# Other PSUM banks for scores, transposes and ffn products in the attention of blocks 2 to 7

## The diff under test

Blocks 0 and 1 stay as they were. From block 2 on each head's scores get two banks of pS (head 0 at column 0, head 1 at column 1024), and the wait between the heads is not made. The transposes of head 1 leave bank 3 of pS for bank 1 of pR; those of head 0 stay in bank 2 of pR. Between the first scores and the last `av` of such a block, groups of `w2` get bank 0 of pR alone, where they took banks 0 and 1 in turn. Where a group's last piece falls into a unit, no more fill is put out in that unit; the pieces that are due come in the next one.

```diff
-S0 = (0, 896)
@@ attn_pieces
     def spread(u, share):
-        nonlocal k
+        nonlocal k, shut
+        if shut == u and u < 16 + LAST - 1:
+            return
         upto = int(len(fill) * min(1.0, (u + share) / SPAN) + 1e-6)
-        for p in fill[k:upto]:
-            first.product(out, p)
-        k = max(k, upto)
+        while k < upto:
+            first.product(out, fill[k])
+            k += 1
+            if n > 1 and u < 16 + LAST - 1 and fill[k - 1][3] == NPC - 1:
+                shut = u
+                return
@@ _number
+            if k in ("sc", "av"):
+                inside = k == "sc" and p[1] > 1 or inside and p[2] < 15
...
-                    r = next(x for x in banks if x < 2 and x not in opened)
+                    r = next(x for x in banks if x < (1 if inside else 2) and x not in opened)
@@ banks
-        self.pT = [ps[:, 1024:1536].bitcast(BF16), self.pS[:, 1536:2048].bitcast(BF16)]
...
-    def score(self, hd, c):
-        return self.pS[:, S0[hd] + 128 * c:S0[hd] + 128 * c + 128]
+    def score(self, n, hd, c, w=1):
+        o = (0, 896 if n < 2 else 1024)[hd] + 128 * c
+        return self.pS[:, o:o + 128 * w]
+
+    def turned(self, n, hd):
+        return self.ring[2].bitcast(BF16) if hd == 0 else (self.sbank(3) if n < 2 else self.ring[1]).bitcast(BF16)
@@ pe: sc
-                        if (hd, c) == (1, 0) and before + own > 4:
+                        if (hd, c) == (1, 0) and n < 2 and before + own > 4:
                             e.wait_ge(S["s_far"], n_far)
...
-                        if (hd, c) == (0, 4):
+                        if n < 2 and (hd, c) == (0, 4):
                             ins.then_inc(S["s_far"], 1)
@@ pe: tp, hd == 1
                     n_tp = U + 1
+                    if n > 1:
+                        if u == 0 and free[1]:
+                            e.wait_ge(S[free[1][0]], free[1][1])
+                        free[1] = ("pt_b", U + 1)
```

More of the change, by code:

```diff
@@ L203, in attn_pieces @@
 def attn_pieces(n, fill=(), norm=(), then=(), lead=0):
-    out, k, kn = [], 0, 0
+    out, k, kn, shut = [], 0, 0, None
     first = FirstSteps()
@@ L369, in _number @@
         self.HAP = {}
-        attn = False
+        attn = inside = False
         banks, opened = [0, 1, 2, 3, 4], set()
@@ L726, in pe @@
                         kslot, o = (1 - n % 2, 128 * (t + c)) if c < before else (n % 2, 128 * (c - before))
-                        ins = e.matmul(self.score(hd, c), self.QT[h, BT * g + 128 * t:BT * g + 128 * (t + 1)],
+                        ins = e.matmul(self.score(n, hd, c), self.QT[h, BT * g + 128 * t:BT * g + 128 * (t + 1)],
                                        self.kt(g, kslot, o, o + 128)[h, :], start=True, stop=True)
-                        if (hd, c) == (0, 4):
+                        if n < 2 and (hd, c) == (0, 4):
                             ins.then_inc(S["s_far"], 1)
@@ L746, in pe @@
                     n_tp = U + 1
+                    if n > 1:
+                        if u == 0 and free[1]:
+                            e.wait_ge(S[free[1][0]], free[1][1])
+                        free[1] = ("pt_b", U + 1)
                 for c in range(w // 128):
                     o = w * hd + 128 * c
-                    ins = e.transpose(self.pT[hd][:, 128 * c:128 * (c + 1)], self.P[U % 3][:, o:o + 128],
+                    ins = e.transpose(self.turned(n, hd)[:, 128 * c:128 * (c + 1)], self.P[U % 3][:, o:o + 128],
                                       self.EYE[:])
@@ L946, in act @@
                 e.wait_ge(S["filled"], F[("tp",) + p[1:]])
-                e.copy(self.PT[:, o:o + w], self.pT[hd][:, 0:w]).then_inc(S["pt_b" if hd else "pt_a"], 1)
+                e.copy(self.PT[:, o:o + w], self.turned(n, hd)[:, 0:w]).then_inc(S["pt_b" if hd else "pt_a"], 1)
             elif k == "ot":
@@ L1155, in dve @@
                     e.wait_ge(S["p_exp"], 2 * U - 1 + hd)
-                e.tensor_tensor_reduce(self.MS[hd][:, 0:w], self.pS[:, S0[hd]:S0[hd] + w],
+                e.tensor_tensor_reduce(self.MS[hd][:, 0:w], self.score(n, hd, 0, w // 128),
                                        self.MASK[:, 640 - w:640], 1.0, 3.0e38,
@@ L1174, in dve @@
                 e.wait_ge(S["filled"], F[("tp",) + p[1:]])
-                e.tensor_copy(self.PT[:, o:o + w], self.pT[hd][:, 0:w]).then_inc(S["pt_b" if hd else "pt_a"], 1)
+                e.tensor_copy(self.PT[:, o:o + w], self.turned(n, hd)[:, 0:w]).then_inc(S["pt_b" if hd else "pt_a"], 1)
             elif k == "wo":
```

## What the kernel has to compute

```python
# x: (8, 2048, 1024)
x = layernorm(x + q * cumsum(k * v) * sigmoid(x @ Wg))      # stage A
for l in range(2):                                          # DEPTH
    q, k, v = split(shift_token(x) @ wqkv[l])               # 8 heads of 64
    q, k = rotary_xpos(l2norm(q) * qs, l2norm(k) * ks)
    # token i sees its own window of 512 and the one before, i - 512 <= j <= i
    x = x + local_attention(q, k, v) @ wo[l]
    h = layernorm(shift_token(x)) @ w1[l]                   # to 2 * 2730
    a, g = split(h)
    x = x + (a * gelu(g)) @ w2[l]                           # back to 1024
x = layernorm(x0 + x)                                       # x0: stage A's result
```

## Where the time went without the edit

| | |
|---|---|
| time, median of 3 runs | 1697.64 us (1696.86 to 1697.92) |
| the profiled execution | 1697.38 us, span 1695.8 us |
| spans of the eight cores | 1690.8 to 1695.8 us |
| granted TensorE clock, share of full | 0.989 to 0.993 |
| busy: PE, DVE, ACT, POOL | 95%, 59%, 47%, 22% |
| chain that ended last, share of PE | 82% |
| PE busy in 680 to 740 us (attention of block 3) | 57.57 of 60 us |
| DVE busy in the same stretch | 51.92 of 60 us |

### Its profile

The page is one execution under the profiler, slowest core; times in us unless marked ns, Lnnn a source line. Parts: engine busy times, 40 slices in busy tenths (PEclk is TensorE's granted clock), DMA queues, the critical chain, the costliest instruction groups (busy, mean ns, idle before and its releaser), DMA issues.

```text
span 1695.8 us, 32180 instructions; the slowest of 8 cores (1690.8 to 1695.8 us)
## 1 busy us (share of the span) xinstructions
PE 1613.3 (95%) x9820; PEld 762.9 (45%) x9820; DVE 998.4 (59%) x1947; ACT 791.8 (47%) x1455; POOL 381.1 (22%) x499
## 2 busy tenths in 40 slices
PE   6998988899999999999999999999999999999995
PEld 2443443444445544554444445544454445444442
DVE  2457776795659444853474448535765677575333
ACT  2455664684456325652453256424563457332211
POOL 3331350352005200430032004300330025000000
PEclk9999999999999999999999999999999999999997
DMA  9960000534755774898668746775566836799991
GB/s 147 167 106 26 14 26 26 88 51 74 111 87 100 123 120 77 135 146 127 100 106 129 122 73 118 115 124 77 107 118 121 165 62 115 125 173 171 162 173 55
DMA packets 40178, 180.71 MB, mean 107 GB/s; under 512 B 4176, under 2 KB 12624, under 8 KB 27344
## 3 DMA queue, kind: packets, MB, share of 16 engines
q0 software_dynamic: 28656, 157.30, 58.3%
q1 hardware_dynamic: 11360, 21.36, 4.1%
HBM read 323.34 MB, written 12.58 MB: 198 GB/s over the span
## 4 chain that ended last, share of the span: by engine, by line
PE 82%; DVE 6%; issue 5%; ACT 4%; DMA 1%; POOL 1%; DVEq 1%; ACTq 0%; POOLq 0%
PE pR L799 19%; PE pS L799 16%; PE pR L816 15%; PE pR L607 9%; PE pS L669 5%; PE pR L785 3%; PE pR L702 3%; PE pS L727 3%; PE pO L772 2%; PE pR L749 2%; PE pS L749 2%; DMA XT<-xT 1%; ACT PROT L937 1%; DVE ROT L1157 1%; PE pS L683 1%
## 5 line engine op out<-in xcount | busy, mean ns | idle before, releaser
L816 PE MATMUL pR<-WA 128*128 128x512 bf16 (+1 forms) x1408 | 358.2, 380 | 0.6 <-issue 0.5
L799 PE MATMUL pR<-HN,WA 128*128 128x512 bf16 (+1 forms) x1488 | 342.8, 379 | 0.0
L799 PE MATMUL pS<-HN,WA 128*128 128x512 bf16 (+1 forms) x1264 | 294.9, 379 | 0.0
L607 PE MATMUL pR<-XT,WA 128*128 128x512 bf16 x1024 | 239.8, 389 | 23.2 <-DMA XT<-xT 13.3
L937 ACT ACTIVATE PROT<-ROT,NM 128x640 bf16<-128x640 f32 (+4 forms) x256 | 193.5, 757 | 110.6 <-DVE NM L1157 100.1
L1329 POOL TENSOR_SCALAR PROT<-PROT,RC 128x640 bf16<-128x640 bf16 (+4 forms) x256 | 208.8, 827 | 159.9 <-DVE RC L1167 157.8
L799 PEld LDWEIGHTS pR<-HN,WA 128*128 128x128 bf16 (+1 forms) x1488 | 146.7, 99 | 174.0 <-issue 1.6
L1157 DVE CUSTOM_DVE_ANT_0 ROT<-pS,MASK 128x640 f32<-128x640 f32 (+4 forms) x256 | 186.3, 730 | 27.2 <-PE pS L727 16.9
L816 PEld LDWEIGHTS pR<-WA 128*128 128x128 bf16 (+1 forms) x1408 | 125.9, 97 | 164.0 <-issue 33.1
L799 PEld LDWEIGHTS pS<-HN,WA 128*128 128x128 bf16 (+1 forms) x1264 | 123.4, 98 | 147.9
L962 ACT ACTIVATE GT<-pS,VEC 128x512 bf16<-128x512 f32 x86 | 59.3, 689 | 233.9 <-PE pS L799 233.9
(11 more groups left out here) (102 smaller groups left out, 1911.9 us busy)
## 6 DMA issues: line engine op xcount, KB each, us to landing
WA<-w_i POOLq DMA_DIRECT2D x80, 1024.0 KB, 9.9
WA<-w_i POOLq DMA_DIRECT2D x64, 704.0 KB, 8.4
outT<-SB SPq DMA_DIRECT2D x32, 256.0 KB, 7.1
WA<-wa POOLq DMA_DIRECT2D x7, 1024.0 KB, 44.9
WQKV<-wqkv_i POOLq DMA_DIRECT2D x6, 1024.0 KB, 48.9
WA<-w_i POOLq DMA_DIRECT2D x8, 768.0 KB, 8.7
TAB<-rope SPq DMA_DIRECT2D x8, 512.0 KB, 4.6
x1h<-XT SPq DMA_DIRECT2D x4, 1024.0 KB, 4.8
```

The costliest lines, as they stand in the source:

```text
L607: ins = e.matmul(bank, self.WA[:, w0 + 128 * j:w0 + 128 * (j + 1)], self.x(j, b), start=(j == 0), stop=(j == DJ - 1))
L799: ins = e.matmul(bank[0:wd, :], self.slot(i)[:, w0 + 128 * j:w0 + 128 * j + wd], self.HN[:, BT * j:BT * (j + 1)], start=(j == 0), stop=(j ...
L816: ins = e.matmul(self.ring[r], self.slot(i)[0:kk, 128 * pc:128 * (pc + 1)], self.hg(pc)[0:kk, :], start=(pc == 0), stop=(pc == NPC - 1))
```

## Measured

The edit cost 2.2% of the run time.

The changed kernel took 1735.67 us (median of 4) beside 1697.25 us before: ratio 1.022, 95% interval 1.020 to 1.024. The loss is 38 us by the medians and 37 by the ratio, well outside the range that was forecast.

What follows compares the result with a forecast made beforehand. TensorE was taken as the bound engine: 1697.6 - 10.8 (removed wait) + 23.5 (standing time) = 1710, taken as 1709 us since some standing may cover VectorE lag paid anyhow; range 1696 to 1719.

Steps and rivals of the forecast that it cites:

- the wait that it named: Attention of blocks 2 to 7: a sole bank's next fill group waits for VectorE's evacuation, behind both score passes and norm step.
- the stop of the fill: Units 4, 8, 11, 15: 3, 6, 2, 5 pieces pushed out; TensorE stands 0.75, 1.3, 0.5, 1.6 us.
- standing time: TensorE in attention of blocks 2 to 7: about 4.2 us a block, 21 in five, perhaps 2.5 in block 4; 23.5 us.
- come back later at full cost: Fill pieces pushed out of units where a group ends: they return at full cost, so the idle time is not refilled.
- the removed wait: Scores in five blocks: ten products take 0.385 us instead of 0.52, 0.135 less in 80 units, 10.8 us off TensorE.
- The rival that was named: Fill bank in attention: evacuations end before TensorE returns, only the removed wait counts, 1687 us; faster was given chance 0.2.

## Looking back

### Why the prediction was wrong

The prediction was 1709 us, from 1696 to 1719; measured were 1735.7. The direction was right, and so was the wait that it named: the changed kernel waits 24.5 us for the evacuation of its only fill bank inside an attention. The main cause of the loss of 37 us is that wait, direct and through the clock: the sole bank, added to a kernel that only had the stop of the fill, took the time from 1706.0 to 1739.6 us, 32 us by their ratios to the kernel before.

**The step that failed: the sum had no term for TensorE's clock.** The prediction added up standing time and said that the deferred pieces "come back later at full cost"; it took that cost at full clock. The kernel before never left 2.4 GHz in the attentions of blocks 2 to 7. After the change the granted clock went to 1.2 GHz at the new waits, those of 2.1 to 2.5 us in block 4 and, on some cores, many of 0.8 to 1.3 us in the other blocks: 27.6 us per core in the mean, which cost about 13.8. That this was the clock and not more waiting was tried: six products of no use in place of standing brought the changed kernel from 1735.7 to 1722.9 us (10 us by the ratios), with 3.8 us at half clock, while the fill resumed no earlier. The Trainium skill, in "TensorE: Matmul & The Clock Gate", Part 1, has the clock of the array set by how busy TensorE has recently been, with 1.2 GHz the idle state. The trace agrees: 0.99 while it stood 2.13 us, then 0.50, with twelve products in 4.32 us and not 2.75.

The clock is not the whole miss. Without its 13.8 us the kernel would still stand at about 1721 us, above the range; two terms of the sum were off as well.

**The standing time: right in the five full blocks, too small in block 4.** The prediction had 4.2 us of standing time for each block with a full window, 21 in five, and 2.5 for block 4, the first of the second layer, which has no block before it: 23.5 in all, less 10.8 for the removed wait, so 12.7 net. In the mean of the cores TensorE's idle time in the five full attentions rose by 22.4 us, although the forecast left out one wait a block (0.32 us, behind a group that ends in the first unit). In block 4 it rose by 6.9. Block 4 lost 11.4 us, of which 4.5 were clock, so 6.9 where 2.5 had been set.

Block 4 was an estimate without rows of its own. In it VectorE's norm step on HN, 0.46 us as a rule, took 1.87 us, and the evacuation stood behind it, so the bank came 2.13 us late. The kernel before already had this step at 1.88 us, while GpSimd issued a DMA and scaled (882.32 to 884.29):

```profile
882.56 1.88 DVE L1110 TENSOR_SCALAR HN<-HN,VEC 128x512 bf16<-128x512 bf16 x1
884.37 0.74 DVE L1232 SCALAR_TENSOR_TENSOR XT<-pR,VEC,XT 128x512 bf16<-128x512 f32 x1
...
882.32 0.58 POOL L1281 DMA_DIRECT2D WA<-w_i  x1 [0.45 <-issue]
882.94 1.35 POOL L1329 TENSOR_SCALAR PROT<-PROT,RC 128x512 bf16<-128x512 bf16 x2
```

No one waited for it there, since the other bank was free. With the norm step put behind the evacuation, and nothing else changed, the kernel took 1709.8 us, two thirds of the loss less; the step itself was shorter there too (1.20 us).

**The removed wait between the heads' scores: the size was right on the scores, and about half of it was given back.** The prediction took ten score products from 0.52 to 0.385 us, 10.8 us over 80 units. The trace has 0.39 us, plain units of 2.74 us where they took 2.88, and 10.6 us less busy time of the scores (66.6 to 56.0). But against a kernel with scores and transposes in their old banks and all else as changed (1739.6 us), the changed kernel is only about 4 us faster, 6.1 us with the clock's share taken off. Where TensorE waits for VectorE's evacuation anyway, earlier scores lengthen that wait: it was 22.0 us with the old scores and 24.5 with the new.

The five full blocks lost 3.0 us each with the clock's share taken off, and not the 2.0 of the sum. Their standing time was as forecast; the time in which TensorE was not idle fell by 7.2 us in all, with the clock's share off, and not by 10.8. The stop of the fill alone, added to the kernel before (1706.0 us), raised that time by 3.0 us in these blocks, beside 5.5 us of idle time. The sum had no term for the 3.0 us; why groups cut short cost TensorE busy time too was not tried.

**The rival that was named,** evacuations done before TensorE is back, 1687 us, did not come about; even with the norm step behind the evacuation 11 to 14 us of waits stayed.

**The stop of the fill** (no more products in a unit in which a group ends) was treated in the prediction as the place where the cost arises. It is the smaller evil: without it the changed kernel took 1786.0 us, with waits of mostly 2 to 3 us, 3.9 at most, and 85.8 us at half clock.

What stays open: the gain of two score banks per head with two fill banks kept. With both transposes in banks of their own, PSUM's eight banks are then one too few, so this wasn't tried.

### What to carry to other kernels

Before a second bank is given up, look up in the trace how long after a group's last product its evacuation ends, with all that stands ahead of it in the reading engine's order; what is off the critical path today, a slow step included, becomes the wait. Where TensorE is nearly always busy, price a new wait twice: its length, and the products behind it at half clock, which here came on some cores at waits of 0.8 us already. If one bank must do, put its evacuation first in the reader's order: here that was worth 25 us.

### What the runs showed of the hardware

- The granted clock fell to half at waits of 0.8 to 2.5 us in a kernel whose TensorE was 94% busy. It did not fall at each of them: in block 3 the slowest core stood up to 1.07 us for its bank and stayed at 1.00, while three others with nearly the same waits fell twice. The cores of one run differ: the same program spent 23.9 us in these attentions at half clock on four cores, 30.7 on three and 34.1 on one.
- One form of VectorE instruction, HN<-HN,VEC on 128x512 bf16, took 0.385 to 1.88 us. Its three slow steps in block 4 measured the same in the kernel before, the changed one and the three others that kept VectorE's order and the stop (0.81, 1.86 to 1.89 and 1.16 us); with the norm step behind the evacuation they took 0.74, 1.20 and 0.50. In the kernel before, the long one lay over a DMA issue of 0.58 and scalings of 1.35 us on GpSimd, from 882.32 to 884.29 us, and ended 0.15 us behind them. In the changed kernel (896.96 against 896.81) and with the step behind the evacuation (887.65 against 887.50, after a later start) it ended 0.15 us behind the same scalings again. That GpSimd held it is argued from these times, not tried. The Trainium skill, in "SBUF — State Buffer", section "Who interferes with whom", says that a VectorE tensor_scalar in a two-port mode and a GpSimd instruction share a port pair that one of them holds to its end; the times here agree.
- Score products of two heads, 64 rows each, cost 0.055 us more per pair of 128 columns (0.28, 0.33 and now 0.39 us for six, eight and ten). A fill product of 512 columns takes 0.217 us (six in 1.30), so 128 columns would take 0.054, an estimate: with each head in banks of its own, the two products of a pair take the time of one.
